# Small tables loaded as 112 and 13 partitions, dense rows and f0 folding placed elsewhere

### Which function is being tuned?

```python
e = jnp.stack([tbl_0[ids[:, 0]], ..., tbl_31[ids[:, 31]]], axis=1)   # 512 x 32 x 32
for W in (filter_0, filter_1):                # 1024 x 128, then 4096 x 128
    z = jnp.einsum('bhd,bmd->bhmd', e, prev)  # prev is e at first
    cur = jax.nn.relu(jnp.einsum('bpd,pn->bnd', z.reshape(b, h * m, d), W[0]))
    prev = cur; outs.append(cur)
z = jnp.sum(jnp.concatenate(outs, axis=1), axis=-1)          # 512 x 256
h = jnp.concatenate([z, dense_ctx], axis=1)                  # 512 x 272
h = jnp.maximum(h @ W_top1 + b_top1, 0.0)
h = jnp.maximum(h @ W_top2 + b_top2, 0.0)
y = h @ W_top3
```

### Which lines change?

Each small table is loaded by two transfers, partitions 0 to 111 and 112 to 124. The loads of the dense rows move from ScalarE's queue to SyncE's, behind f1, into tensors of their own; the splitting of the dense rows moves into unit 1 of the main steps. The folding of f0 moves from behind the first comparison of the second group to behind its last. The copies of `low` and the joins of a group move in between the work on the next groups.

```diff
-PV = 125
+PV, PV_MAIN = 125, 112
+AT_DENSE, AT_DENSE_REST = 24, 27
-        dense_raw = scratch[:, raw_end:raw_end + BATCH]
-        wt1_d_raw = scratch[:, raw_end + BATCH:raw_end + BATCH + MLP1]
-
-        first = raw_end + BATCH + MLP1
+        first = raw_end
+        dense_raw = sb("dense_raw", [P, BATCH])[:, :]
+        wt1_d_raw = sb("wt1_d_raw", [P, MLP1])[:, :]
...
             for g, (per, fields) in enumerate(PICKS):
                 for i, h in enumerate(fields):
-                    sp.dma_start(small[g][:, i * per * COLS:(i + 1) * per * COLS],
-                                 tables[h].rearrange("(p k) d -> p (k d)", k=per)).then_inc(small_in[g], 16)
+                    rows_of = tables[h].rearrange("(p k) d -> p (k d)", k=per)
+                    for a, b in ((0, PV_MAIN), (PV_MAIN, PV)):
+                        sp.dma_start(small[g][a:b, i * per * COLS:(i + 1) * per * COLS],
+                                     rows_of[a:b, :]).then_inc(small_in[g], 16)
             sp.dma_start(fa[:, :, :], w1a).then_inc(f0_in, 16)
...
             sp.dma_start(f1_raw.rearrange("m (h n) -> m h n", n=FEATS),
                          f1.rearrange("(h m) n -> m h n", m=FEATS)).then_inc(f1_in, 16)
+            sp.wait_ge(dense_cleared, 2)
+            for g in range(REP):
+                part = slice(g * FIELDS, g * FIELDS + DENSE)
+                sp.dma_start(dense_raw[part, :], dense_t).then_inc(dense_in, 16)
+                sp.dma_start(wt1_d_raw[part, :], wt1[2 * P:2 * P + DENSE, :]).then_inc(dense_in, 16)
...
             pe.wait_ge(f1_split, 1)
-            pe.wait_ge(dense_parted, 5)
...
             pe.wait_ge(mlp_in, 16 * 5)
+            pe.wait_ge(dense_parted, 5)
...
+            def copy_low(g):
+                act.wait_ge(picked, steps_to[g])
+                nc.scalar.copy(low[:, first_of[g]:first_of[g] + len(PICKS[g][1]), :],
+                               picked_ps[g][:, :, 2, :]).then_inc(low_copied, 1)
+
+            def part_dense():
+                act.wait_ge(dense_in, 16 * 2 * REP)
+                nc.scalar.copy(dense_p[:, :], dense_raw).then_inc(dense_parted, 1)
+                nc.scalar.copy(wt1_dp[:, :], wt1_d_raw).then_inc(dense_parted, 1)
+
             act.preload_act_table(ACT.Relu)
             act.sem_inc(scaled_done, SCALED0)
-            act.wait_ge(dense_cleared, 2)
-            for g in range(REP):
-                part = slice(g * FIELDS, g * FIELDS + DENSE)
-                act.dma_start(dense_raw[part, :], dense_t).then_inc(dense_in, 16)
-                act.dma_start(wt1_d_raw[part, :], wt1[2 * P:2 * P + DENSE, :]).then_inc(dense_in, 16)
...
             for g in range(len(PICKS)):
-                act.wait_ge(small_in[g], 16 * len(PICKS[g][1]))
+                act.wait_ge(small_in[g], 2 * 16 * len(PICKS[g][1]))
...
                     nc.scalar.copy(pieces[g][:, :, s, :], src).then_inc(cut, 1)
-            act.wait_ge(dense_in, 16 * 2 * REP)
-            nc.scalar.copy(dense_p[:, :], dense_raw).then_inc(dense_parted, 1)
-            nc.scalar.copy(wt1_dp[:, :], wt1_d_raw).then_inc(dense_parted, 1)
+                if g > 0:
+                    copy_low(g - 1)
             act.wait_ge(f1_in, 16)
             nc.scalar.copy(f1_hi[:, :], f1_raw).then_inc(f1_hi_done, 1)
-            for g, (per, fields) in enumerate(PICKS):
-                act.wait_ge(picked, steps_to[g])
-                nc.scalar.copy(low[:, first_of[g]:first_of[g] + len(fields), :],
-                               picked_ps[g][:, :, 2, :]).then_inc(low_copied, 1)
+            copy_low(len(PICKS) - 1)
...
+                        if unit == 1 and q == AT_DENSE:
+                            part_dense()
...
+            def rest_of_dense():
+                dve.wait_ge(dense_parted, 2)
+                for p_, raw, start, width in ((dense_p, dense_raw, 2 * FIELDS, 2 * FIELDS),
+                                              (wt1_dp, wt1_d_raw, FIELDS, FIELDS),
+                                              (wt1_dp, wt1_d_raw, 3 * FIELDS, FIELDS)):
+                    part = slice(start, start + width)
+                    nc.vector.tensor_tensor(p_[part, :], raw[part, :], p_[part, :].bitcast(f32),
+                                            ALU.subtract).then_inc(dense_parted, 1)
...
-                if (g, k) == (1, 0):
+                if (g, k) == (1, PICKS[1][0] - 1):
                     dve.wait_ge(f0_in, 48)
                     nc.vector.tensor_tensor(f0[:, :, :], fa[:, :, :], fb[:, :, :], ALU.add).then_inc(f0_folded, 1)
...
-                if (g, k) == (2, 0):
-                    dve.wait_ge(dense_parted, 2)
-                    for p_, raw, start, width in ((dense_p, dense_raw, 2 * FIELDS, 2 * FIELDS),
-                                                  (wt1_dp, wt1_d_raw, FIELDS, FIELDS),
-                                                  (wt1_dp, wt1_d_raw, 3 * FIELDS, FIELDS)):
...
-            for g in range(len(PICKS)):
-                join(g)
+                if k == per - 1 and g > 0:
+                    join(g - 1)
+            join(len(PICKS) - 1)
...
+                        if unit == 1 and q == AT_DENSE_REST:
+                            rest_of_dense()
```

More of the change, by code:

```diff
@@ L750, in _ @@
                                                 ALU.subtract).then_inc(f0_parted, 1)
-                if (g, k) == (2, 0):
-                    dve.wait_ge(dense_parted, 2)
-                    for p_, raw, start, width in ((dense_p, dense_raw, 2 * FIELDS, 2 * FIELDS),
-                                                  (wt1_dp, wt1_d_raw, FIELDS, FIELDS),
-                                                  (wt1_dp, wt1_d_raw, 3 * FIELDS, FIELDS)):
-                        part = slice(start, start + width)
-                        nc.vector.tensor_tensor(p_[part, :], raw[part, :], p_[part, :].bitcast(f32),
-                                                ALU.subtract).then_inc(dense_parted, 1)
-            for g in range(len(PICKS)):
-                join(g)
+                if k == per - 1 and g > 0:
+                    join(g - 1)
+            join(len(PICKS) - 1)
             dve.wait_ge(f1_hi_done, 1)
```

### What does the profiler show before the change?

How to read it: one execution, slowest core, us unless ns; L and a number is a source line. 1 busy time by engine, 2 the same in 40 slices (tenths; PEclk the granted TensorE clock), 3 DMA queues, 4 the chain that set the end, 5 groups by cost and what they waited for, 6 DMA issues and landing times.

```text
span 896.5 us, 14027 instructions
## 1 busy us (share of the span) xinstructions
PE 862.7 (96%) x3574; PEld 653.3 (73%) x3574; DVE 780.1 (87%) x2345; ACT 666.6 (74%) x2224; POOL 694.9 (78%) x384
## 2 busy tenths in 40 slices
PE   2599999999999999999999999999999999999998
PEld 1367777777777777777777777777777777777784
DVE  4979988889998888899988888998888988988883
ACT  4557777777788777778787777778777778787783
POOL 6408899998777999999667899998876677666782
PEclk9999999999999999999999999999999999999999
DMA  7222322222222212233222122322211222222000
GB/s 191 85 75 80 83 79 60 49 65 72 77 77 80 77 42 55 74 80 79 77 74 61 43 69 75 80 82 79 72 40 50 70 78 76 78 77 60 18 1 0
DMA packets 48909, 61.41 MB, mean 68 GB/s; under 512 B 11301, under 2 KB 23361, under 8 KB 48834
## 3 DMA queue, kind: packets, MB, share of 16 engines
q1 hardware_dynamic: 44866, 58.39, 23.3%
q0 software_dynamic: 3712, 1.91, 1.5%
q10 hardware_dynamic: 256, 0.26, 0.1%
HBM read 56.46 MB, written 4.07 MB: 68 GB/s over the span
## 4 chain that ended last, share of the span: by engine, by line
PE 90%; DVE 6%; SPq 1%; issue 1%; DMA 1%; ACT 1%; DVEq 0%; ACTq 0%
PE y_ps L463 25%; PE y_ps L465 25%; PE y_ps L464 25%; PE cur_ps L392 13%; DVE scaled L804 2%; SPq L270 1%; DMA f0s<-w1s 1%; DVE z L698 1%; PE cur_ps L395 1%; DVE scaled L738 1%; PE y_ps L505 1%; DVE sums L812 0%; PE y_ps L424 0%; DVE z L655 0%; PE a_ps L382 0%
## 5 line engine op out<-in xcount | busy, mean ns | idle before, releaser
L622 ACT ACTIVATE scaled<-y_ps,x 128x128 f32<-128x128 f32 x2048 | 586.7, 375 | 161.7 <-PE y_ps L465 158.1
L804 DVE SCALAR_TENSOR_TENSOR scaled<-y_ps,x,scaled 128x128 f32<-128x128 f32 x2048 | 564.5, 343 | 84.2 <-PE y_ps L465 78.7
L349 POOL TENSOR_TENSOR scaled<-scaled 128x2048 f32<-128x2048 f32 (+2 forms) x192 | 532.0, 2771 | 119.6 <-DVE scaled L804 90.5
L463 PE MATMUL y_ps<-f_hi,cur_hi 128*128 128x512 f32 x1024 | 452.2, 442 | 1.6 <-DVE cur_lo L674 1.6
L465 PE MATMUL y_ps<-f_hi,cur_lo 128*128 128x512 f32 x1024 | 400.0, 391 | 0.0
L464 PE MATMUL y_ps<-f_lo,cur_hi 128*128 128x512 f32 x1024 | 399.8, 390 | 0.0
L463 PEld LDWEIGHTS y_ps<-f_hi,cur_hi 128*128 128x128 f32 x1024 | 192.3, 188 | 70.7 <-DVE scaled L804 30.8
L464 PEld LDWEIGHTS y_ps<-f_lo,cur_hi 128*128 128x128 f32 x1024 | 192.4, 188 | 64.8 <-issue 29.8
L465 PEld LDWEIGHTS y_ps<-f_hi,cur_lo 128*128 128x128 f32 x1024 | 192.2, 188 | 41.2
L392 PE MATMUL cur_ps<-z,f 128*128 128x512 f32 x256 | 131.4, 596 | 1.7 <-DVE z L655 1.0
L323 POOL DMA_INDIRECT rows<-tbl,ids_next x96 | 91.1, 949 | 27.0 <-issue 18.5
(11 more groups left out here) (85 smaller groups left out, 223.3 us busy)
## 6 DMA issues: line engine op xcount, KB each, us to landing
b_rows<-xt_dram SPq DMA_DIRECT2D x248, 128.0 KB, 2.6
a_rows<-xt_dram SPq DMA_DIRECT2D x124, 64.0 KB, 1.9
b_rows<-xt_dram SPq DMA_DIRECT2D x124, 64.0 KB
xt_dram<-xt SPq DMA_DIRECT2D x62, 64.0 KB
rows<-tbl,ids_next POOLq DMA_INDIRECT x96
wt_sb<-wt SPq DMA_DIRECT2D x2, 512.0 KB, 9.6
scaled<-tbl SPq DMA_DIRECT2D x8, 125.0 KB
scaled<-tbl SPq DMA_DIRECT2D x4, 156.2 KB
```

Of the source, the lines that this page charges most:

```text
L349: nc.gpsimd.tensor_tensor(t[:, :, 0:half, :], t[:, :, 0:half, :], t[:, :, n - half:n, :], ALU.add).then_inc(pool_chain, 1)
L463: nc.tensor.matmul(bank, hi, f1_hi[:, cols], start=True, stop=False)
L622: mul = nc.scalar.mul(scaled[:, (u % 2) * J + j, row + r, :], y_ps[step % YB][:, r, :], x[:, u, j, h:h + 1])
L804: nc.vector.scalar_tensor_tensor(a, y_ps[step % YB][:, r, :], x[:, u, j, h:h + 1], a, ALU.mult, ALU.add).then_inc(macs, 1)
```

### How fast was the old version?

| | |
|---|---|
| time, median of 3 (lowest to highest) | 898.37 us (897.87 to 898.62) |
| profiled execution: its time, its span | 898.51 us, 896.5 us |
| PE busy | 862.7 us (96%) |
| VectorE (DVE) busy | 780.1 us (87%) |
| ScalarE (ACT) busy | 666.6 us (74%) |
| GpSimd (POOL) busy | 694.9 us (78%) |
| first matmul of the main steps (L463) begins | 52.59 us |
| data moved | 61.41 MB, mean 68 GB/s |

### What was expected?

TensorE's matmuls fill the span from 52.6 us on, so only the start-up can shrink: x_twice some 9 us earlier, less at most half a microsecond for the dense work, from 898.37 to 889.5 us, range 886.5 to 893.5.

### Did it help?

New time over old: 0.9965, so close to no change.

The changed kernel takes 895.05 us (median of 7 runs, 894.92 to 896.03), the kernel before 898.37 us (7 runs): a ratio of 0.9965, 95% interval 0.9953 to 0.9976. It is 3.3 us faster, where 8.9 were forecast. The profiled execution spans 893.3 us, against 896.5.

What follows compares the result with a forecast made beforehand.

Steps and rivals of the forecast that it cites:

- The step that failed: Unit 1 of the main steps: six buffer banks absorb the dense work on a 91% busy VectorE, costing at most half a microsecond.
- the tables land earlier when split: Start-up loads: small tables spread over more transfer engines land near 8, 11 and 15 us.
- the f0 fold stops interrupting: VectorE in the start-up: the 5.96 us wait for f0 tables inside group 1 goes; the fold itself takes 1.6 us.
- the gathers then become the floor: GpSimd in the start-up: gathers do not move, the last begins at 27.12 and lands near 30 us, a floor for x_twice.
- The start-up gain: Start-up: x_twice begins near 30.5 us instead of 39.65, some 9 us earlier, and what follows keeps its length.
- steps of one sum: Start-up on VectorE: first pick near 11 us, then 22 comparisons, f0 and one join to about 28, last two joins to 30.
- The other side: Start-up and main steps: 13-partition transfers land tables late, f1_hi delays low, dense work stalls TensorE; about 901 us, slower 0.03.

### Why was the prediction wrong?

The outcome has one main cause: the start-up became 7.4 us shorter, and the dense rows' subtractions, moved from the start-up into unit 1 of the main steps, took 5.1 us of that back. With those subtractions put eleven steps earlier in the same unit, and ScalarE's copies for them too, only 0.47 us were lost, and the kernel took 889.83 us instead of 895.05 (1.6 us of that difference are a start-up that happened to be shorter). The lead over the kernel before (how much earlier the same matmul begins) was 7.4 us at the first main matmul and 2.3 after unit 2. Then 0.9 us came back in units 5 and 6: the kernel before takes 25.98 and 26.40 us for these, with a wait of TensorE for VectorE's products in unit 6, and the changed one 25.67 and 25.81 without it. The other kernels that had stalled in unit 2 gained there too, and those that had not did not; why was not tested. 7.4 - 5.1 + 0.9 = 3.2, the difference of the spans (896.5 and 893.3).

**The step that failed** is the sentence that the dense work would meet a VectorE that is 91% busy, that six banks of buffer would absorb it, and that it would cost at most half a microsecond. It cost 5.1 us. VectorE worked at no bank from 94.9 to 100.2 us, 5.2 us, and TensorE stood still for 3.5, so the banks absorbed about 1.7, the difference. There are three reasons.
- The work became longer. The three subtractions read both operands from SBUF. While GpSimd adds, which reads SBUF too, each waits for the running addition to end: they took 2.36, 1.65 and 1.10 us, against 0.69 in the start-up, and each ended 0.55 us after an addition (97.32, 99.00 and 100.13 us, after 96.77, 98.45 and 99.58). The Trainium skill says this in "SBUF — State Buffer", section "SBUF: two separate sides": VectorE with two SBUF inputs and a GpSimd instruction that reads SBUF share a port pair, and whoever comes first keeps it for the whole instruction. The traces agree: at step 16, where GpSimd only issues gathers, the same three took 0.69 us each, and the kernel took 889.83 us. VectorE's scaling just before them, with one operand in PSUM, took 0.29 us an instruction beside the same additions and 0.28 with GpSimd idle (1.13 us for 4, from 46.91 on).
- The place had no room. Late in a unit VectorE has other work, and the next unit's products wait behind it. Even with GpSimd idle, 2.1 us at the last step of unit 6 cost 2.3 us; at step 16 of unit 1 they cost 0.47. At step 29 of unit 1 the loss was 1.7 us without GpSimd's additions and 3.3 with them. How the loss at step 27, where the change has them, divides between the two was not measured.
- The stall slowed what came after. After 3.52 us without work TensorE was granted half its clock (0.50, the level of 1.2 GHz) until 104.2 us; from 101.34 on that is 2.9 us at half speed, 1.4 us lost. Stall and slow clock make 4.9 of the 5.1.

With the subtractions left in the start-up, behind the last join, nothing was lost in the main steps (890.21 us) and at most 0.6 us before them; there VectorE had idle time.

**Right, with sizes off.** That the tables land earlier when split, that the f0 fold stops interrupting, and that the gathers then become the floor: all of that happened. The start-up gain was put at 9 us and was 7.4 in the profile (8.2 to 9.0 in others with the same start-up). The gathers were taken to land near 30 us; x_twice could begin only at 32.5, because the MLP weights, 1 MB issued from 25.2 us on, were transferred at the same time. With these loads issued behind the first row transfers x_twice began at 30.05, and the kernel took 893.02 us.

**Why the parts do not add up.** The forecast took split and new order as steps of one sum. Alone, the split gave a lead of 6.6 us and the order one of 7.8; together 7.4. Each of them by itself takes away most of VectorE's wait for the f0 tables (5.96 us before, 1.15 with the split, 1.04 with the order), which cannot be gained twice. And with either alone x_twice waits for the last join (33.52 and 32.66 us), while with both the joins are done at 29.62 and the gathers end last; with the MLP loads out of their way the lead was 9.8 us. The split alone, with the dense work where it was, took 892.33 us, better than the whole change. On the split, the Trainium skill ("DMA: Bandwidth & Descriptors", section "Why a DMA increments its semaphore by 16 and not by 1") says that such a transfer uses the largest number of engines up to 16 that divides the partitions: 5 for 125, 16 for 112. No view here shows engines one by one, so this cause is not shown; that with the split alone the last group was cut at 14.6 instead of 20.8 us agrees with it.

**The other side** that the prediction named, late tables and a late f1, did not come: f1_hi began at 25.0 instead of 28.0 us. But half of that sentence was the true danger, TensorE stalled by the dense work.

### What carries over to other kernels?

Work moved out of a start-up is not free because an engine shows some idle share where it lands: look up what GpSimd is doing at that very step, and whether TensorE waits for VectorE there. Subtractions like these, with both operands in SBUF, belong where GpSimd does not add (here: where it issues gathers, 0.69 us each), or where VectorE already idles. And once a chain is shortened down to the next one, shorten that one too: with the MLP loads issued later the lead at the first main matmul was 9.8 to 10.2 us instead of 7.4 to 9.0, and with the dense work also at step 16 the kernel took 888.58 us.

### What did the runs show of the hardware?

The wait goes both ways. GpSimd's last addition (L364) took 1.00 us beside the subtractions and 0.74 elsewhere. With the MLP loads moved, a GpSimd copy (L264) that began at 30.85, while VectorE subtracted f1_lo (29.28 to 33.70), ended at 34.19, 0.48 us after that subtraction, so it took 3.34 us; in the changed kernel such a copy took 0.60 us with VectorE out of the way (34.39 to 34.99), and one that met only the last 0.6 us of the subtraction took 1.10.

From the start of the last gather's issue to the first use of its rows it took 5.61 us in the changed kernel and 3.85 to 4.94 in six others, with the MLP loads issued just before, and 2.27 to 2.35 in three kernels where these loads came later.
